# Large convolution on 8x16-pixel tiles: matrices spread on chip, no sums of pairs, x in rows of four channels

## Chip, cores and metric

One Trainium2 chip. One program runs on all 8 NeuronCores at the same time, each core with its own data. The metric is device time in microseconds (us), that of the slowest core. Engines: PE is TensorE, DVE VectorE, ACT ScalarE, POOL GpSimd, SP SyncE, which here issues nearly all DMAs. "L466" is a line of the kernel.

## The reference

Two blocks follow each other on x of 16 images, 96 channels, 56 x 56 pixels. Only the first half of the first block is touched by the change:

```python
# x normalized over channels at each pixel, then
def _dw_conv_bn(x, w, gamma, beta):           # one kernel per channel
    k = w.shape[-1]; p = k // 2
    y = conv_general_dilated(x, w, strides (1, 1), padding ((p, p), (p, p)), feature_group_count=C)
    mean, var = mean and var of y over batch and pixels, per channel
    return (y - mean) * rsqrt(var + EPS) * gamma + beta
out = _dw_conv_bn(x, w_large, ...)            # 31 x 31
out = out + _dw_conv_bn(x, w_small, ...)      # 5 x 5
```

It is added to x (x1). Behind it come a binarized FFN with quantization by groups of images, windowed attention, and a mixture of four experts. The batch statistics need all 16 images, so every core convolves all 16 images for all 96 channels; each core keeps only the six images (168 of 448 columns) of which it needs the result.

## The kernel before

**Stages, in order of time.** Stage 1, `norm_statistics`: mean and deviation over channels at each pixel, from x in 24 chunks of 4 channels, and the preparation of weights beside it. Stage 2, `convolve`: the two convolutions, channel by channel. Stage 3: `ffn_first`, `ffn_second`, `ffn_join`. Then attention and the experts.

**Layout of stage 2.** The 128 partitions hold two rows of an image: pixel w of the even row on partition w, of the odd row on partition 72 + w; 56 to 71 are zero. The 448 columns are 16 images times 28 pairs of rows. One TensorE product with a 128 x 128 band matrix of taps convolves along both rows for one distance between pairs of rows. A value is split in two halves of 16 bits, so each product is three (`three_products`: hi x hi, hi x lo, lo x hi; L466 to L468).

**Saving by sums.** The pairs are split into even and odd ones (`HALF_ROWS` = 14 each). The even pairs' result is Q + R, the odd ones' P - Q - R', where P is the product of the *sum* of an even and an odd pair with the sum of two matrices. So there are 9 shifts each for Q, R and P (`shifted`), on 176 to 224 columns and less, instead of four sets of as many. GpSimd adds the pairs (`add_pairs`, L433) and Q and R (`combine`, L441, L443), VectorE makes the odd pairs (`odd_pairs`, L582). The small convolution takes 5 products with their three halves.

**Matrices.** `taps` (two halves of 128 x 2952) is read from a line of padded taps in DRAM, partition p starting one element later than p - 1, so that every window of 128 columns is a band matrix. `sum_taps` (128 x 9 x 128 x 2) comes from a second array in DRAM that stage 1 makes (`taps_sums`). Both are loaded anew for each channel (`load_taps`), three channels ahead (`RING`); x itself is loaded by `load_channel`, two DMAs of 56 partitions for a channel, four ahead (`PLACES`).

**Order of work.** Each engine runs its list of steps for each channel with a lag, written by hand with `staggered`: in step s, VectorE does prepare(s-1), low_halves(s-1), odd_pairs(s-4), moments(s-5), finish(s-7), variance(s-6); ScalarE halves(s-1), finish(s-7), copy_qr(s-3), copy_small(s-3), deviation(s-6); TensorE convolve_channel(s-3) and then averages(s-5); SyncE loads x of channel c, then waits for the end of the convolution c-3 and loads the taps of c. Every wait is a semaphore; an engine that waits does nothing behind it.

## Time and profile before

| | |
|---|---|
| median of 3 runs | 2110.49 us (2070.3, 2110.49, 2154.91) |
| profiled execution, span of the slowest core (core 5) | 2072.7 us |
| spans of the 8 cores | 2034.9 to 2072.7 us |
| stage 1 (0 to 137 us) / stage 2 (137 to 1151 us) / rest | 137 / 1014 / 922 us |
| busy over the span: PE, DVE, ACT, POOL | 83%, 67%, 42%, 46% |
| moved by DMA | 269 MB, nearly all in stages 1 and 2 |

The span runs from the first to the last instruction of the profiled execution, which lies at the lower end of the timed runs. Busy shares are means over stages with different limits, so each stage is read by itself: in the rows below, a window shows each engine's busy time, the granted TensorE clock (1.00 is 2.4 GHz, half of it 1.2 GHz), the busy share of the 16 DMA engines and what they moved. A matmul's shown duration includes its passage through the array; the start-to-start distance is its price in a row of matmuls.

### The profile page before, as it was taken

What the parts mean: (1) busy time and instruction counts of PE and PEld (TensorE: products, weight loads), DVE (VectorE), ACT (ScalarE), POOL (GpSimd) and SP (SyncE); (2) the same over time, 40 slices, a digit from 0 to 9 for tenths busy, and PEclk for the clock granted to TensorE, in tenths of its full rate; (3) what the DMA queues carried; (4) which work ended last, traced back from release to release, by engine and by line L of the source; (5) the groups of instructions that cost most, each with busy time, mean ns of one, the idle gap of its engine ahead of it and who ended that gap; (6) DMA issues with size and microseconds to landing.
All of it is one profiled execution on the core that took longest, in us unless ns stands there. A gap on an engine that the chain in (4) does not pass through costs nothing. (4 is left out here: it accounts for less than half of the span.)

```text
span 2072.7 us, 43498 instructions; the slowest of 8 cores (2034.9 to 2072.7 us)
## 1 busy us (share of the span) xinstructions
PE 1718.5 (83%) x16602; PEld 1371.0 (66%) x16602; DVE 1392.1 (67%) x3307; ACT 864.5 (42%) x1487; POOL 946.7 (46%) x1178
## 2 busy tenths in 40 slices
PE   5668997998998999899889587673788888589998
PEld 2348887888888888888889353331466666465665
DVE  6964454556765655566556796676687878566887
ACT  2422222222222222222222464442677777457776
POOL 5732342344544444343434775886244444432333
PEclk9879999999999999999999798996788888758999
DMA  8898989999899889898894000000000000002121
GB/s 196 213 205 222 222 217 233 220 238 242 217 247 240 219 240 240 233 246 235 229 237 149 1 1 0 1 1 0 2 2 2 2 2 2 2 3 68 59 60 50
DMA packets 176144, 269.23 MB, mean 130 GB/s; under 512 B 13092, under 2 KB 147752, under 8 KB 175714
## 3 DMA queue, kind: packets, MB, share of 16 engines
q1 hardware_dynamic: 173432, 262.46, 49.2%
q10 hardware_dynamic: 2506, 3.99, 0.7%
q8 instruction: 133, 2.18, 0.4%
q14 instruction: 73, 0.60, 0.1%
HBM read 261.72 MB, written 4.69 MB: 129 GB/s over the span
## 5 line engine op out<-in xcount | busy, mean ns | idle before, releaser
L466 PE MATMUL p_qr_bank<-p_x_hi,taps 128*128 128x208 f16 (+5 forms) x1728 | 437.9, 260 | 16.0 <-DVE p_x_lo L574 16.0
L467 PE MATMUL p_qr_bank<-p_x_lo,taps 128*128 128x208 f16 (+5 forms) x1728 | 443.2, 260 | 0.0
L468 PE MATMUL p_qr_bank<-p_x_hi,taps 128*128 128x208 f16 (+5 forms) x1728 | 437.6, 260 | 0.0
L441 POOL TENSOR_TENSOR p_q_plus_r<-p_qr 128x224 f32<-128x224 f32 x96 | 61.5, 641 | 416.8 <-ACT p_qr L536 415.8
L564 DVE TENSOR_TENSOR p_cent<-x_c,pix_mean 128x448 f32<-128x448 f32 x96 | 68.0, 708 | 269.4 <-DMA x_c<-in_x_pix 269.3
L528 ACT ACTIVATE p_x_hi<-p_norm 128x448 f16<-128x448 f32 x96 | 55.4, 577 | 396.5 <-DVE p_norm L568 394.8
L466 PE MATMUL p_p_bank<-p_s_hi,sum_taps 128*128 128x176 f16 (+4 forms) x864 | 211.2, 247 | 0.0
L467 PE MATMUL p_p_bank<-p_s_lo,sum_taps 128*128 128x176 f16 (+4 forms) x864 | 210.1, 247 | 0.0
L468 PE MATMUL p_p_bank<-p_s_hi,sum_taps 128*128 128x176 f16 (+4 forms) x864 | 208.9, 247 | 0.0
L466 PEld LDWEIGHTS p_qr_bank<-p_x_hi,taps 128*128 128x128 f16 x1728 | 178.7, 103 | 21.3 <-issue 17.3
L1689 POOL TENSOR_TENSOR a_p_lo<-a_p_f,a_p_hi 128x384 f16<-128x384 f32 x128 | 114.2, 913 | 169.0 <-ACT a_p_f L1556 168.2
L468 PEld LDWEIGHTS p_qr_bank<-p_x_hi,taps 128*128 128x128 f16 x1728 | 175.5, 102 | 4.0
L467 PEld LDWEIGHTS p_qr_bank<-p_x_lo,taps 128*128 128x128 f16 x1728 | 174.1, 101 | 3.8
L553 ACT ACTIVATE p_small_part<-p_y_small,p_offset,p_gain 128x168 f32<-128x168 f32 x96 | 50.6, 527 | 282.0 <-DVE p_offset L624 282.0
L2140 DVE TENSOR_TENSOR m_h_lo<-m_h,m_h_hi 128x1176 f16<-128x1176 f32 x64 | 129.1, 2017 | 32.4 <-ACT m_h_hi L2130 32.4
L433 POOL TENSOR_TENSOR p_pair_sum<-p_norm 128x224 f32<-128x224 f32 x96 | 61.3, 639 | 175.0 <-DVE p_norm L568 174.9
L2160 POOL TENSOR_TENSOR x<-x,m_y 96x392 f32<-96x392 f32 x64 | 65.7, 1026 | 153.2 <-DVE m_y L2148 153.2
L466 PE MATMUL p_small<-p_x_hi,taps 128*128 128x208 f16 (+2 forms) x480 | 133.3, 278 | 0.0
L468 PE MATMUL p_small<-p_x_hi,taps 128*128 128x208 f16 (+2 forms) x480 | 132.9, 277 | 0.0
L467 PE MATMUL p_small<-p_x_lo,taps 128*128 128x208 f16 (+2 forms) x480 | 132.9, 277 | 0.0
L518 PE MATMUL p_means<-p_part,p_average 128*128 128x16 f32 x192 | 35.9, 263 | 100.9 <-DVE p_whole L598 98.6
L1063 POOL TENSOR_SCALAR f_h<-f_h 128x420 f32<-128x420 f32 x42 | 94.1, 2240 | 35.7 <-DVE f_h_hi L1024 35.7
(358 smaller groups left out, 5131.1 us busy)
## 6 DMA issues: line engine op xcount, KB each, us to landing
taps<-lines SPq DMA_DIRECT2D x192, 738.0 KB, 8.4
sum_taps<-sum_lines SPq DMA_DIRECT2D x96, 576.0 KB, 12.4
p_x_in<-in_x_pix SPq DMA_DIRECT2D x48, 392.0 KB
x_c<-in_x_pix SPq DMA_DIRECT2D x192, 98.0 KB
m_gates<-gates SPq DMA_DIRECT2D x16, 588.0 KB, 4.1
x<-in_x_rev SPq DMA_DIRECT2D x12, 672.0 KB, 15.4
out<-x SPq DMA_DIRECT2D x16, 147.0 KB, 3.3
a_index<-in_rel_index ACTq DMA_DIRECT2D x1, 1200.5 KB
```

Of the source, the lines that this page charges most:

```text
L433: pool.tensor_tensor(by_batch(pair_sum[:, v, :]), pairs[:, 0], pairs[:, 1], ALU.add).then_inc(paired, 1)
L441: pool.tensor_tensor(by_batch(q_plus_r[:, v, :]), q, r[:, :, 1:HALF_ROWS + 1], ALU.add).then_inc(qr_added, 1)
L466: pe.matmul(out, t_hi, hi, start=first, stop=False)
L467: pe.matmul(out, t_hi, lo, start=False, stop=False)
L468: return pe.matmul(out, t_lo, hi, start=False, stop=last)
L528: act.activation(x_hi[:, v, :], norm[:, v, :], ACT.Copy).then_inc(hi_made, 1)
L553: act.activation(small_part[:, v, :], y_small[:, c % KEPT, 0:SCOLS], ACT.Identity, scale=gain[:, v, 1:2], bias=offset[:, v, :]).then_inc(s ...
L564: dve.tensor_tensor(cent[:], x_c[:, u, :], pix_mean[:], ALU.subtract).then_inc(centred, 1)
L1063: pool.tensor_scalar(own(h, t % 2), own(h, t % 2), QMAX, None, ALU.min).then_inc(pool_clipped, 1)
L1689: pool.tensor_tensor(p_lo[:, u, bank].rearrange("p h q -> p (h q)"), p_f[:, u, bank], p_hi[:, u, bank].rearrange("p h q -> p (h q)"), ALU. ...
L2140: dve.tensor_tensor(h_lo[:, s % 4], h[:, u], h_hi[:, s % 4], ALU.subtract).then_inc(lo_made[u], 1)
L2160: pool.tensor_tensor(tile_of(T * i + v), tile_of(T * i + v), y[:, u, :], ALU.add).then_inc(added[u], 1)
```

## The change

- **Tiles.** For the large convolution the 128 partitions become a tile of 8 rows x 16 columns of pixels (partition 8c + r), the 448 columns 4 tiles across (`CBLOCKS`) x 7 down (`RBLOCKS`) x 16 images. A 31 x 31 kernel reaches one tile to either side (b = -1, 0, 1) and two up and down (a = -2 to 2): 15 block matrices (`BLOCK_SHIFTS`), each three products, over 4 - |b| times 7 - |a| times 16 columns. No sums of pairs, no even and odd.
- **Matrices.** The DRAM line holds the taps with a pitch of `STEP` = 48. A DMA brings 128 x 1920 for each half; the 15 matrices are written on chip by `spread_taps`: for each b one copy of 128 x 640 elements of 16 bits, whose source steps 48 elements (96 bytes). ScalarE copies the high half (`spread_high`), VectorE the low half (`spread_low`).
- **x to tiles.** The normalized x stays in the layout of two rows (`pix_x`), which the small convolution reads. For each pair of channels SyncE moves it to tiles (`tile_x`) with 8 DMAs from SBUF to SBUF, packets of 896 bytes. `tile_x` is cleared once.
- **y back to rows.** ScalarE copies the result out of PSUM in two parts (`copy_large`; the last tile's columns outside the image are set to zero by a scale), VectorE takes the moments there, and SyncE moves the six images that the core keeps back to two-row layout (`y_rows`) with 8 DMAs per channel, packets of 168 bytes. VectorE's last instruction of a channel reads from there.
- **Loads.** x arrives in rows of 4 channels on all 128 partitions, one DMA per chunk in stage 1 and one per pair of channels in stage 2 (`load_pair`); small taps come by a DMA of their own. Stage 1 no longer makes sums of taps nor clears x_in and x_c.
- **Order.** In step s VectorE does moments(s-5), spread_low(s-3), prepare(s-1), low_halves(s-1), finish(s-7), variance(s-6); ScalarE halves(s-1), spread_high(s-3), finish(s-7), copy_large(s-4), copy_small(s-4), deviation(s-6); TensorE convolve_channel(s-4), averages(s-5); SyncE small taps of s-2, taps of s, tiles of the pair that ends with s-1, x, rows of y of s-5. The new waits are in the diff.
- **After stage 2.** x1's columns now run through rows in natural order, so image tiles of the FFN are no longer cut in runs (`image_tile`).

```diff
+TR, TC = 8, 16
+RBLOCKS, CBLOCKS = HW // TR, 4
+BROW = RBLOCKS * B
+STEP = TC + TC + KL // 2 + 1
+LARGE_AT = TR * STEP + TC
+RUN = (KL + TR) * STEP + STEP
+LINE = RUN + (TR - 1) * STEP + TC
...
-def load_taps(sp, lines, sum_lines, channel_buffers, c):
...
+def load_taps(sp, lines, channel_buffers, c):
...
     for half in range(2):
-        sp.dma_start(taps[c % RING][:, half, :], bass.AP(lines.tensor, lines.offset + half * C * LINE + c * LINE,
-                                                         [[1, PIX], [1, RUN]])).then_inc(t_loaded[c % RING], 16)
-    sp.dma_start(sum_taps[c % RING][:].rearrange("p s m h -> p s (m h)"),
-                 bass.AP(sum_lines.tensor, sum_lines.offset + c * FAST * WINDOW * 2,
-                         [[2, PIX], [2 * WINDOW, FAST], [1, 2 * PIX]])).then_inc(t_loaded[c % RING], 16)
...
-def load_channel(sp, x_pix, channel_buffers, c):
...
+        sp.dma_start(taps[c % RING][:, half, :], bass.AP(lines.tensor, lines.offset + (half * C + c) * LINE,
+                                                         [[1, TC], [STEP, TR], [1, RUN]])).then_inc(t_loaded[c % RING], 16)
...
+def load_small_taps(sp, small_lines, channel_buffers, c):
...
+    sp.dma_start(small_taps[c % RING][:], bass.AP(small_lines.tensor, small_lines.offset + c * SMALL_LINE,
+                                                  [[1, PIX], [C * SMALL_LINE, 2], [1, SMALL_RUN]])).then_inc(small_loaded[c % RING], 16)
...
+def load_pair(sp, x_pix, channel_buffers, n):
...
+    first = 2 * n % PER_LOAD
+    sp.dma_start(x_c[:, n % PLACES], x_pix[2 * n // PER_LOAD, :, first:first + 2, :]).then_inc(x_loaded[n % PLACES], 16)
...
-                    sp.dma_start(x_in[PITCH * parity:PITCH * parity + HW, n % XRING],
-                                 x_pix[n * CH:(n + 1) * CH, HW * parity:HW * (parity + 1), :].rearrange("c p n -> p c n")
-                                 ).then_inc(x_loaded[n % XRING], 16)
...
+                sp.dma_start(x_in[:, n % XRING], x_pix[n]).then_inc(x_loaded[n % XRING], 16)
...
+            pool.memset(tile_x[:], 0.0).then_inc(tiles_set, 1)
...
-            def taps_sums():
...
+    BLOCK_SHIFTS = [(a, b) for b in (0, -1, 1) for a in (0, -1, 1, -2, 2)]
...
+        pix_x = sb("p2_pix_x", [PIX, RING, TR // 2, 2, 2, BROW], F16)
+        matrices = sb("p2_matrices", [PIX, 2, 2, 3, 5, PIX], F16)
...
+        y_rows = sb("p2_y_rows", [PIX, KEPT, TR // 2, SLOT_RUN])
...
+        def all_shifts(c, half, b):
+            whole = taps[c % RING][:, half, :]
+            return bass.AP(whole.tensor, whole.offset + TC * (b + 1), [list(whole.ap[0]), [STEP * TR, 5], [1, TC], [STEP, TR]])
+        def spread_taps(eng, c, half, act=None):
+            for b in (0, -1, 1):
+                to = matrices[:, c % 2, half, b + 1].rearrange("p a (c r) -> p a c r", r=TR)
+                if act is None:
+                    mm = eng.tensor_copy(to, all_shifts(c, half, b))
+                else:
+                    mm = eng.activation(to, all_shifts(c, half, b), act)
+            return mm
+        def turned_rows(c):
+            whole = y_rows[:, c % KEPT, TR // 2 - 1, :]
+            return bass.AP(whole.tensor, whole.offset, [list(whole.ap[0]), [-SLOT_RUN, TR // 2], [RBLOCKS, SLOTS], [1, RBLOCKS]])
...
+            def move_rows(c):
+                sp.wait_ge(y_copied, 2 * c + 2)
+                before(sp, large_done, c - KEPT + 1)
+                source, to = y[:, c % Y_KEPT, :], y_rows[:, c % KEPT, :, :]
+                per, per_to = Y_KEPT * COLS, KEPT * TR // 2 * SLOT_RUN
+                for j in range(CBLOCKS):
+                    cols = min(TC, HW - TC * j)
+                    for e in range(2):
+                        rows = bass.AP(source.tensor, source.offset + (TR * (TC - cols) + e) * per + j * BROW,
+                                       [[2 * per, cols * TR // 2], [1, SLOT_RUN]])
+                        place = PITCH * e + HW - TC * j - cols
+                        sp.dma_start(bass.AP(to.tensor, to.offset + place * per_to, [[per_to, cols], [SLOT_RUN, TR // 2], [1, SLOT_RUN]]),
+                                     rows).then_inc(y_moved[c % Y_KEPT], 16)
+            def move_to_tiles(c):
+                if c % 2 == 1:
+                    n = c // 2
+                    sp.wait_ge(lo_made, c + 1)
+                    before(sp, large_made, 2 * (n - RING) + 2)
+                    source, to = pix_x[:, n % RING, :, :, :, :], tile_x[:, n % RING, :, :, :, :]
+                    per, run = RING * 4 * COLS, 4 * BROW
+                    for j in range(CBLOCKS):
+                        cols = min(TC, HW - TC * j)
+                        for e in range(2):
+                            rows = bass.AP(source.tensor, source.offset + (PITCH * e + TC * j) * per, [[per, cols], [run, TR // 2], [1, run]])
+                            sp.dma_start(bass.AP(to.tensor, to.offset + e * per + j * run, [[2 * per, cols * TR // 2], [1, run]]),
+                                         rows).then_inc(x_moved[n % RING], 16)
+            def load_next(c):
+                if c % 2 == 1 and c // 2 + PLACES < C // 2:
+                    sp.wait_ge(centred, c + 1)
+                    load_pair(sp, x_pix, channel_buffers, c // 2 + PLACES)
+            def load_next_taps(c):
+                if c + RING < C:
+                    sp.wait_ge(hi_spread, c + 1)
+                    sp.wait_ge(lo_spread, c + 1)
+                    load_taps(sp, lines, channel_buffers, c + RING)
+            def load_next_small_taps(c):
+                if c % X1_CHUNK == 0:
                     n = c // X1_CHUNK
                     sp.dma_start(x1[:, n * X1_CHUNK:(n + 1) * X1_CHUNK, :], x_rev[n]).then_inc(x1_loaded[n % 2], 16)
                 if c == EXPERTS_LOADED:
                     experts.load(sp)
-                if c >= PLACES:
...
+                if c + RING < C:
+                    sp.wait_ge(conv_done, c + 1)
+                    load_small_taps(sp, small_lines, channel_buffers, c + RING)
...
+            sp.wait_ge(rows_cleared, 1)
+            sp.wait_ge(tiles_set, 1)
+            staggered(C, [(load_next_small_taps, MOMENTS), (load_next_taps, SPREAD), (move_to_tiles, PREPARE), (load_next, PREPARE),
+                          (move_rows, MOMENTS)])
...
-            def add_pairs(c):
...
-            def combine(c):
...
-            staggered(C, [(add_pairs, PREPARE), (combine, CONVOLVE), (join, FINISH), (add_squares, FINISH)])
+            staggered(C, [(join, FINISH), (add_squares, FINISH)])
...
             def convolve_channel(c):
-                v = c % RING
-                pe.wait_ge(t_loaded[v], 48 * (c // RING + 1))
+                n, v = c // 2, c % 2
+                pe.wait_ge(hi_spread, c + 1)
+                pe.wait_ge(lo_spread, c + 1)
+                pe.wait_ge(x_moved[n % RING], MOVES * 16 * (n // RING + 1))
+                before(pe, y_copied, c - 1, 2)
+                out = large[:, c % 2, 0:COLS].rearrange("p (j n) -> p j n", n=BROW)
+                hi, lo = (tile_x[:, n % RING, :, v, half, :] for half in range(2))
+                for k, (a, b) in enumerate(BLOCK_SHIFTS):
+                    cols = lambda s, t: t[:, max(0, s[1]):CBLOCKS + min(0, s[1]), max(0, s[0]) * B:(RBLOCKS + min(0, s[0])) * B]
+                    mm = three_products(cols((-a, -b), out), matrices[:, c % 2, 0, b + 1, a + 2, :], matrices[:, c % 2, 1, b + 1, a + 2, :],
+                                        cols((a, b), hi), cols((a, b), lo), k == 0, k == len(BLOCK_SHIFTS) - 1)
+                mm.then_inc(large_made, 1)
...
+                pe.wait_ge(small_loaded[c % RING], 16 * (c // RING + 1))
                 pe.wait_ge(hi_made, c + 1)
                 pe.wait_ge(lo_made, c + 1)
-                band = lambda at: (taps[v][:, 0, at:at + PIX], taps[v][:, 1, at:at + PIX])
...
+            def spread_high(c):
+                act.wait_ge(t_loaded[c % RING], 32 * (c // RING + 1))
+                before(act, large_made, c - 1)
+                spread_taps(act, c, 0, ACT.Copy).then_inc(hi_spread, 1)
+            def copy_large(c):
+                act.wait_ge(large_made, c + 1)
+                before(act, stats, c - Y_KEPT + 1, 3)
+                if c >= Y_KEPT:
+                    act.wait_ge(y_moved[c % Y_KEPT], MOVES * 16 * (c // Y_KEPT))
+                whole = (CBLOCKS - 1) * BROW
+                by_batch = lambda t: t.rearrange("p (j r b) -> p j b r", r=RBLOCKS, b=B)
+                by_row = lambda t: t.rearrange("p (j b r) -> p j b r", r=RBLOCKS, b=B)
+                act.activation(by_row(y[:, c % Y_KEPT, 0:whole]), by_batch(large[:, c % 2, 0:whole]), ACT.Copy).then_inc(y_copied, 1)
+                act.activation(y[:, c % Y_KEPT, whole:COLS].rearrange("p (b r) -> p b r", b=B),
+                               large[:, c % 2, whole:COLS].rearrange("p (r b) -> p b r", b=B),
+                               ACT.Identity, scale=in_tile[:, 0:1]).then_inc(y_copied, 1)
...
+            staggered(C, [(halves, PREPARE), (spread_high, SPREAD), (finish, FINISH), (copy_large, CONVOLVE), (copy_small, CONVOLVE),
+                          (deviation, VARIANCE)])
...
-            def odd_pairs(c):
...
+            def spread_low(c):
+                dve.wait_ge(t_loaded[c % RING], 32 * (c // RING + 1))
+                before(dve, large_made, c - 1)
+                spread_taps(dve, c, 1).then_inc(lo_spread, 1)
             def moments(c):
-                dve.wait_ge(odd_done, c + 1)
-                dve.wait_ge(even_done, c + 1)
+                dve.wait_ge(y_copied, 2 * c + 2)
...
+                dve.wait_ge(y_moved[c % Y_KEPT], MOVES * 16 * (c // Y_KEPT + 1))
+                dve.scalar_tensor_tensor(by_slot(x1[:, c, :]), turned_rows(c), gain[:, v, 0:1], by_slot(x1[:, c, :]),
                                          ALU.mult, ALU.add).then_inc(large_done, 1)
...
-            staggered(C, [(prepare, PREPARE), (low_halves, PREPARE), (odd_pairs, COMBINE), (moments, MOMENTS), (finish, FINISH), (variance, VARIANCE),
-                          (prepare_weights, 0)])
+            dve.tensor_reduce(in_tile[:], ident[:].rearrange("p (c r) -> p c r", r=TR)[:, CBLOCKS * TC - HW:TC, :], AX.XY,
+                              ALU.add).then_inc(tile_mask_made, 1)
+            staggered(C, [(moments, MOMENTS), (spread_low, SPREAD), (prepare, PREPARE), (low_halves, PREPARE), (finish, FINISH),
+                          (variance, VARIANCE), (prepare_weights, 0)])
```

## Rows read from the trace of the kernel before

**Rows 1.** windows of stage 1 and stage 2: us, engines, clock, DMA share, GB/s

```profile
0.00:137.00 137.00, 80.66 (x192) 36.10 (x192) 107.90 (x140) 45.86 (x29) 80.19 (x65) 0.89 0.88 205
137.00:1120.00 983.00, 885.43 (x9206) 835.65 (x9207) 563.28 (x1854) 242.69 (x559) 392.21 (x645) 0.96 0.90 232
```

**Rows 2.** page part 5, one instruction of DVE per channel

```profile
L564 DVE TENSOR_TENSOR p_cent<-x_c,pix_mean 128x448 f32<-128x448 f32 x96 | 68.0, 708 | 269.4 <-DMA x_c<-in_x_pix 269.3
```

**Rows 3.** one line's view, ScalarE's last operation of a channel

```profile
L553 ACT ACTIVATE p_small_part<-p_y_small,p_offset,p_gain x96: 526/527/529, 193.5 to 1150.7; 128x168 f32<-128x168 f32 x96
```

**Rows 4.** timeline of TensorE: start, duration, first and last matmuls of a channel

```profile
602.61 0.26 PE L466 MATMUL p_qr_bank<-p_x_hi,taps 128*128 128x224 f16 x1
...
607.36 0.35 PE L466 MATMUL p_small<-p_x_hi,taps 128*128 128x448 f16 x1
607.55 0.35 PE L467 MATMUL p_small<-p_x_lo,taps 128*128 128x448 f16 x1
...
611.30 0.23 PE L468 MATMUL p_p_bank<-p_s_hi,sum_taps 128*128 128x160 f16 x1
...
611.84 0.26 PE L466 MATMUL p_qr_bank<-p_x_hi,taps 128*128 128x224 f16 x1
```

**Rows 5.** page part 6, the DMAs of stage 2: count, KB each, us to landing

```profile
taps<-lines SPq DMA_DIRECT2D x192, 738.0 KB, 8.4
sum_taps<-sum_lines SPq DMA_DIRECT2D x96, 576.0 KB, 12.4
...
x_c<-in_x_pix SPq DMA_DIRECT2D x192, 98.0 KB
...
x<-in_x_rev SPq DMA_DIRECT2D x12, 672.0 KB, 15.4
out<-x SPq DMA_DIRECT2D x16, 147.0 KB, 3.3
```

**Rows 6.** one line's view, durations of SyncE's issue

```profile
L120 SPq DMA_DIRECT2D taps<-lines x192: 327/430/7986, 115.5 to 1111.7; - x192
...
L2084 SPq DMA_DIRECT2D out<-x x16: 316/322/323, 1890.4 to 2069.7; - x16
```

**Rows 7.** timeline of VectorE within one channel

```profile
608.87 0.62 DVE L590 BATCH_NORM_STATS2 p_part<-p_y 128x6 f32<-128x448 f32 x1
...
610.13 0.16 DVE L614 RECIPROCAL p_rdev<-p_dev 128x2 f32<-128x2 f32 x1
```

**Rows 8.** timeline of VectorE at stage 2's start

```profile
137.12 0.62 DVE L564 TENSOR_TENSOR p_cent<-x_c,pix_mean 128x448 f32<-128x448 f32 x1
...
139.11 0.63 DVE L574 TENSOR_TENSOR p_x_lo<-p_norm,p_x_hi 128x448 f16<-128x448 f32 x1 [0.71 <-ACT p_x_hi L528]
```

**Rows 9.** timeline of ScalarE in the same channel

```profile
602.27 0.54 ACT L536 ACTIVATE p_qr<-p_qr_bank 128x464 f32<-128x464 f32 x1
602.71 0.53 ACT L543 ACTIVATE p_y_small<-p_small 128x448 f32<-128x448 f32 x1
```

**Rows 10.** groups by line and shape, ScalarE in the whole run

```profile
L528 ACT ACTIVATE p_x_hi<-p_norm 128x448 f16<-128x448 f32 x96 | 55.4, 577 | 396.5 <-DVE p_norm L568 394.8 <-PE p_p_bank L468 1.8
...
L530 ACT ACTIVATE p_s_hi<-p_pair_sum 128x224 f16<-128x224 f32 x96 | 37.4, 390 | 64.8 <-POOL p_pair_sum L433 58.7
```

**Rows 11.** groups by line and shape, VectorE in the whole run

```profile
L288 DVE CAST p_sums_halves<-p_sums 96x2304 f16<-96x2304 f32 x1 | 2.3, 2343 | 0.0
...
L1746 DVE CAST w_hi<-m_first 98x1536 f16<-98x1536 f32 x1 | 0.9, 948 | 0.0
```

**Rows 12.** groups by line and shape, GpSimd in stage 3

```profile
L844 POOL TENSOR_TENSOR f_cent<-x,f_mean 128x384 f32<-128x384 f32 x42 | 36.6, 873 | 5.4 <-DVE f_mean L818 2.2
L851 POOL TENSOR_TENSOR f_norm<-f_cent,f_rstd 128x384 f32<-128x384 f32 x42 | 34.7, 826 | 11.2 <-PE f_back L873 9.8 <-DVE f_rstd L825 1.3
```

**Rows 13.** groups of VectorE in stage 1

```profile
L290 DVE TENSOR_TENSOR p_sums_halves<-p_sums,p_sums_halves 96x2304 f16<-96x2304 f32 x1 | 3.7, 3699 | 0.0
...
L262 DVE MEMSET p_x_in<- 128x1792 f32 x2 | 3.1, 1552 | 3.4 <-PEq L2167 3.1 <-issue 0.3
```

398 lines of the change are left out of this document (154 added, 244 removed).

## Prediction

> **What bounds the kernel now.** I read the windows first, by stage. Stage 2, the convolution, is 983 of 2073 us. In it TensorE is busy 90% of the time (885 us) at a granted clock of 0.96, and the DMA engines have a busy share of 0.90 at 232 GB/s. VectorE is at 57% (563 us), ScalarE at 25% [rows 1]. So two resources stand at nine tenths, and the next question is which of them ends last. The period of a channel comes from ScalarE's last operation on it: 95 periods between 193.5 and 1150.7 us, 10.08 us each [rows 3]. Against that stands one undisturbed channel on TensorE: its first matmul starts at 602.61, its last at 611.30, the next channel's first at 611.84, a period of 9.23 us with almost no gap [rows 4]. So 9.2 us is TensorE's own pace and 0.85 us per channel is lost on average. The loss has one name: VectorE's first instruction on a channel waits 269 us in all for the load of x, 2.8 us per channel [rows 2]. It waits because x queues behind the tap matrices: per channel the queue carries 2 x 738 + 576 + 2 x 98 + 672/8 = 2332 KB [rows 5], and its taps land 8.4 and 12.4 us after their issue. VectorE's lateness reaches TensorE at the small product of the averages, which stands behind the convolution in TensorE's order. TensorE first, DMA close behind it: both must fall for a gain, and nothing else may rise to 9 us.
>
> **TensorE.** Before: 96 matmuls over 3 x 6304 = 18,912 columns (9 products of even rows, 9 of odd, 9 of the sums, 5 of the small kernel, times three). After: 15 shifts over 16 x 29 x 10 = 4640 columns, and 448 + 336 + 96 + 336 + 96 = 1312 of the small kernel, times three: 60 matmuls, 17,856 columns. Before took about 8.75 us for its columns, 0.463 ns a column [rows 4]; the 448-column matmul started its successor after 0.19 us, 0.424 ns a column. After has mostly long matmuls (240 to 448 columns), so I take 0.43: 7.7 us, bounds 7.6 and 8.3. The averages and the gap round them stay at 611.84 - 611.30 less a matmul, 0.45 us. TensorE's floor is 8.15 us, bounds 8.05 and 8.75.
>
> **DMA.** Taps 2 x 480, small taps 208, x 224, x_rev 84, rows moved to tiles 196, rows of y moved back 74: 1746 KB, three quarters of before. At the rate of before (232 GB/s at share 0.90, thus 258 at full share) that is 6.9 us of a channel. The packets change too: 448 of 168 bytes and 224 of 896 bytes per channel are new, 1152 of 512 bytes go. I take 7 us, with 6 below and, if the smallest packets cost as much as the 512-byte ones, 8 above. In any case the wait for x of 0.85 us should go.
>
> **SyncE's queue.** It issues 5 DMAs per channel now and 15.6 after: 2 taps, 1 small, half an x, 4 of tiles (eight per pair), 8 of y, an eighth of x_rev. An issue takes 0.32 us at least and 0.43 in the median for taps [rows 6]: 12.5 x 0.33 + 3 x 0.43 = 5.4 us, at 0.43 throughout 6.7 us. Both are under the period. In its order a wait for spread_high holds the eight tile moves behind it: spread_high ends some 8 us into a step (0.6 + 1.3 + 2.0 + 1.3 + 0.6 + 1.9, the parts worked out below), two taps take 0.9 and the eight moves 2.8, so the last goes out near 12 us; their consumer starts two steps after, at 17.6 us. With 147 KB landing in 3.3 us in a quiet stage [rows 5] they arrive at about 15.5; with the 8.4 us of the loaded queue they'd be 3 us late once per pair. I count nothing here, and keep the loaded figure for a rival.
>
> **VectorE and ScalarE: the new ring.** Each engine works its orders strictly in turn, so the longest circle through both sets a floor. I follow it: VectorE's moments of a channel (608.87 to 610.13, 1.26 us [rows 7]); spread_low, three copies; cent and norm with their handover to ScalarE (137.12 to 139.11 less the 0.71 us in which ScalarE worked, 1.3 us [rows 8]); ScalarE's halves (0.6 with the handover); spread_high, three copies; finish (0.43, as operations of 0.53 follow each other 0.44 apart [rows 9]); copy_large in two parts (about 0.85); then the moments of the next channel wait for exactly that copy. Handovers add 0.2. Sum: 4.7 us plus six copies of 640 elements. **ScalarE's copy:** 448 elements take 577 ns and 224 take 390 [rows 10], so 203 + 0.835 x 640 = 738 ns, started 0.64 us apart. **VectorE's copy:** no row shows 16-bit to 16-bit with a stride of 96 bytes. Above lies the cast of 2304 elements with a strided result, 2343 ns or 1.02 ns each; below lies the contiguous cast of 1536 in 948 ns, 0.62 each [rows 11]. That gives 0.72 and 0.40 us. I take the upper, as its pattern is the strided one. The ring is then 4.7 + 3 x 0.72 + 3 x 0.64 = 8.8 us, and with the lower 7.8, under TensorE's 8.15. VectorE alone: 5.9 us busy now (563/95), less 0.7 for the sum and the odd rows, plus 2.0, is 7.2 us, with the 0.7 us it waits for ScalarE 7.9: not the bound, but near. GpSimd loses three of its seven operations and gains none. That a stride alone costs little is what GpSimd shows: reading x1 in runs of four and writing every 96th element took 873 ns, the contiguous product of the same size 826 [rows 12].
>
> The Trainium skill (VectorE: DVE Perf Modes, "What auto-detection actually checks") has a copy from SBUF to SBUF run at two elements a cycle when the outermost dimensions fit, without asking for a unit stride; by that the copy would be at the 0.40 us end, and the rival "TensorE" below would be the outcome. The Trainium skill (SBUF, State Buffer, "Door 1: The DMA port swizzle", its note on cachelines) speaks against the change: an access that goes to a new 16-byte line each time pays a penalty, and here every element does. [...]
>
> **Stage 1.** x comes in one DMA of 128 partitions per chunk instead of two of 56, and the DMA share is 0.88 in stage 1 [rows 1]. Bytes rise by a seventh, rows grow fourfold. VectorE, busy 108 of 137 us there [rows 1], loses the sums of taps (3.7 us, and 2.3 of the cast in rows 11) and the clearing of x_in (3.1) [rows 13]: 9 us in these rows, some 14 with the smaller ones beside them. GpSimd also loses two clearings and gains tile_x. I take 15 us off, bounds 5 and 30; what is late next is VectorE's and GpSimd's adding of squares.
>
> **Ends of stage 2, stage 3.** The first seven steps took 56.5 us (137 to 193.5). After: some 12 us until the first tiles are moved behind the first taps, then 3.5 channels of 8.8, is 43 plus a little: 10 us less. The drain gains two hops, moves and their landing: 3 us more. x2_copied and biased lose two small operations: nothing.
>
> **Sum.** 95 x (10.08 - 8.8) = 122; 122 + 10 + 15 - 3 = 144. The profiled execution's span is 2072.7 us, hardly above the lowest run (2070.3) and 38 under the median of 2110.5; 2073 - 144 = 1929. For the scatter that lifts the median I add a few us: 1935.
>
> **The rivals.**
> TensorE bounds. The copies on VectorE run at the lower price, the ring falls to 7.8, and the period is 8.15: 188 us in place of 122, about 1870. For it: the contiguous cast. Against: no strided row is as fast.
> The strided reads cost double (the slower outcome). Place: spread_low and spread_high; 1.37 and 1.17 us per copy, ring 4.7 + 4.1 + 3.5 = 12.3 us; 95 x 2.2 = 211 more, less 22 of the other terms: 2262. It decides from the point where a pair of copies takes 1.8 us together (1.36 forecast). Against: rows 12.
> SyncE's queue bounds. An issue lengthened to 0.64 us makes 10 us; the taps' longest was 8 us, when the queue was full [rows 6]. Late tile moves give the same, 3 us per pair: about 2030 to 2050. It decides at 8.8/15.6 = 0.56 us.
> The DMA load isn't lifted: small packets keep the share at 0.9, the period at 9.6 to 10, time 2020 to 2060.
>
> **How the numbers follow.** Ring 0.42, TensorE 0.24, SyncE's queue or late moves 0.13, DMA not lifted 0.11, double price 0.10. Faster or slower counts from 2%, about what a measurement of this kernel can tell from no change, so below 2068: the first two, and most of SyncE and DMA, 0.77; within it 0.13; slower 0.10. The range goes from the TensorE case with its stage 1 bound (1850) to a period of 9.9 us plus the scatter of 38 (2065); it leaves out the double price and the edges.
>
> **What would show it.** Right: a period of 8.5 to 9.1 us; VectorE's copies at 0.65 to 0.75 and ScalarE's at 0.74; TensorE's first matmul of a channel waiting for matrices or rows of spread_high some 0.5 us; DMA share 0.65 to 0.85; no long wait for x. Wrong: copies of over 0.9 us, tile moves on the list of what TensorE waits for, SyncE issuing without pause, or a TensorE column over 0.47 ns in tiles whose runs are cut by the shifts.

## The result, and the profile after

The changed kernel is slower: 2486.9 us in the median of 4 runs (2454.3 to 2494.3) against 2100.0 for the kernel before (2070.3 to 2154.9). The ratio is 1.191, 95% interval 1.179 to 1.203; it leaves out executions in which the cores of one die ran at a lower clock than the others. The profiled execution took 2454.3 us; its slowest core spans 2452.5 us, 379.8 more than before. The forecast was 1935 us, range 1850 to 2065: the time lies far outside it, on the other side.

First the windows of the two stages of the kernel after (us, then busy time and instructions of PE, weight loads, VectorE, ScalarE, GpSimd, then granted clock, DMA share, GB/s); they answer to [rows 1]:

```profile
0.00:118.20 118.20, 79.41 (x192) 36.87 (x192) 96.59 (x138) 45.86 (x29) 71.65 (x66) 0.93 0.84 246
118.20:1490.00 1371.80, 939.00 (x5764) 610.26 (x5764) 971.70 (x1949) 699.29 (x833) 180.10 (x363) 0.83 0.63 124
```

Stage 1 became 19 us shorter, stage 2 is 394 us longer. In it no resource is near full: TensorE 68% at a granted clock of 0.83, VectorE 71%, ScalarE 51%, the DMA engines 63%. Where nothing is full and the time is long, a ring of waits sets it. The same operation of ScalarE as in [rows 3], now at L574, gives the period:

```profile
L574 ACT ACTIVATE p_small_part<-p_y_small,p_offset,p_gain x96: 669/675/699, 186.2 to 1525.8; 128x168 f32<-128x168 f32 x96
```

(1525.8 - 186.2) / 95 = 14.10 us in the mean, where [rows 3] had 10.08; in the steady part, away from both ends, it is 14.65. The whole difference by this operation: its first comes 7.3 us earlier (186.2 for 193.5), 95 periods take 382.4 us more, and what follows the last takes 4.7 more (926.7 for 922.0). Together: 379.8.

What the engines do and what they wait for is in the page's costliest groups (busy us, mean ns, then idle time before them and its releaser):

```profile
L485 PE MATMUL p_large<-tile_x,p_matrices 128*128 128x240 f16 (+5 forms) x1440 | 506.7, 352 | 258.1 <-ACT p_matrices L374 258.1
...
L374 ACT ACTIVATE p_matrices<-taps 128x640 f16<-128x640 f16 x288 | 495.0, 1782 | 0.0
L372 DVE COPY p_matrices<-taps 128x640 f16<-128x640 f16 x288 | 484.6, 1735 | 0.0
L536 ACT ACTIVATE p_pix_x<-p_norm 128x448 f16<-128x448 f32 x96 | 55.4, 577 | 674.8 <-DVE p_norm L592 669.0
...
L610 DVE BATCH_NORM_STATS2 p_part<-p_y 128x6 f32<-128x448 f32 x96 | 60.2, 627 | 304.5 <-ACT p_y L554 300.9
```

The two copies L372 and L374 are the new work: 1735 and 1782 ns each, where the forecast had 720 and 738. ScalarE waits 669 us for VectorE's `norm`, VectorE 301 us for ScalarE's `p_y`, and TensorE 258 us for ScalarE's matrices: each waits for another, none for the DMA; the 269 us for x of [rows 2] are gone. The timeline of one channel shows the circle, first VectorE (start us, duration, instruction, wait):

```profile
817.67 0.63 DVE L610 BATCH_NORM_STATS2 p_part<-p_y 128x6 f32<-128x448 f32 x1 [3.27 <-ACT p_y L554]
...
819.24 5.05 DVE L372 COPY p_matrices<-taps 128x640 f16<-128x640 f16 x3
824.20 0.61 DVE L588 TENSOR_TENSOR p_cent<-x_c,pix_mean 128x448 f32<-128x448 f32 x1
824.85 0.63 DVE L592 TENSOR_TENSOR p_norm<-p_cent,pix_rstd 128x448 f32<-128x448 f32 x1
...
832.33 0.63 DVE L610 BATCH_NORM_STATS2 p_part<-p_y 128x6 f32<-128x448 f32 x1 [3.27 <-ACT p_y L554]
```

then ScalarE:

```profile
825.51 0.58 ACT L536 ACTIVATE p_pix_x<-p_norm 128x448 f16<-128x448 f32 x1 [7.16 <-DVE p_norm L592]
825.99 5.15 ACT L374 ACTIVATE p_matrices<-taps 128x640 f16<-128x640 f16 x3
831.05 0.67 ACT L574 ACTIVATE p_small_part<-p_y_small,p_offset,p_gain 128x168 f32<-128x168 f32 x1
831.62 0.43 ACT L553 ACTIVATE p_y<-p_large 128x336 f32<-128x336 f32 x1
831.95 0.35 ACT L554 ACTIVATE p_y<-p_large,p_in_tile 128x112 f32<-128x112 f32 x1
```

From start to start: moments 1.57, VectorE's copies 4.96, sub and mul with the handover 1.31, half 0.48, ScalarE's copies 5.06, small part 0.57, the two copies out of PSUM with their handover 0.71: 14.66 us, the whole period. Ten of it are the six copies, 4.64 the rest.

TensorE waits in every turn and comes back at half its clock. Its row in the same channel:

```profile
801.89 0.56 PE L485 MATMUL p_large<-tile_x,p_matrices 128*128 128x448 f16 x1 [2.28 <-ACT p_matrices L374]
...
804.91 0.47 PE L485 MATMUL p_large<-tile_x,p_matrices 128*128 128x320 f16 x1
805.18 0.47 PE L486 MATMUL p_large<-tile_x,p_matrices 128*128 128x320 f16 x1
...
805.67 0.30 PE L485 MATMUL p_large<-tile_x,p_matrices 128*128 128x320 f16 x1
805.81 0.30 PE L486 MATMUL p_large<-tile_x,p_matrices 128*128 128x320 f16 x1
```

320 columns take 0.27 us until 805.2 and 0.14 us from 805.7 on: 1.2 GHz behind the idle time, then 2.4. The 3.6 us from 801.9 to 805.5 would have been 1.8 at full clock, so some 1.8 us per channel are lost. They lie in the shadow of the ring: the channel's last product ends at 811.5 us, and ScalarE fetches the result at 816.97.

SyncE's queue (first issue, time for all of the row):

```profile
816.52 1.21 SPq L119 DMA_DIRECT2D taps<-lines  x2
817.83 5.47 SPq L413 DMA_DIRECT2D tile_x<-p_pix_x  x8
...
824.00 5.09 SPq L398 DMA_DIRECT2D p_y_rows<-p_y  x8
```

An issue of a move takes 0.64 to 0.68 us, not the 0.33 taken from [rows 6]: 15.6 issues, at 0.55 to 0.68 us, are 10 us per channel. Here this is hidden too.

### The profile page after: what moved, and what is told of

Its sections match the earlier page's. It is cut to its first block and busy times, and to the rows that moved or that the text cites. A ratio compares the mean times of both kernels' runs of the same rounds, so it can differ in the third digit from the quotient of the medians.

```text
span 2452.5 us, 37879 instructions; the slowest of 8 cores (2443.2 to 2452.5 us)
## 1 busy us (share of the span) xinstructions
PE 1782.3 (73%) x13146; PEld 1149.6 (47%) x13146; DVE 1798.6 (73%) x3396; ACT 1335.1 (54%) x1771; POOL 722.6 (29%) x890
## 3 DMA queue, kind: packets, MB, share of 16 engines
q8 instruction: 106, 1.74, 0.3%
## 5 line engine op out<-in xcount | busy, mean ns | idle before, releaser
L485 PE MATMUL p_large<-tile_x,p_matrices 128*128 128x240 f16 (+5 forms) x1440 | 506.7, 352 | 258.1 <-ACT p_matrices L374 258.1
L486 PE MATMUL p_large<-tile_x,p_matrices 128*128 128x240 f16 (+5 forms) x1440 | 504.8, 351 | 0.0
L487 PE MATMUL p_large<-tile_x,p_matrices 128*128 128x240 f16 (+5 forms) x1440 | 500.4, 348 | 0.0
L374 ACT ACTIVATE p_matrices<-taps 128x640 f16<-128x640 f16 x288 | 495.0, 1782 | 0.0
L372 DVE COPY p_matrices<-taps 128x640 f16<-128x640 f16 x288 | 484.6, 1735 | 0.0
L536 ACT ACTIVATE p_pix_x<-p_norm 128x448 f16<-128x448 f32 x96 | 55.4, 577 | 674.8 <-DVE p_norm L592 669.0
L468 POOL TENSOR_TENSOR x<-x,p_small_part 128x168 f32<-128x168 f32 x96 | 51.8, 540 | 1208.8 <-ACT p_small_part L574 1208.8
L485 PEld LDWEIGHTS p_large<-tile_x,p_matrices 128*128 128x128 f16 x1440 | 162.6, 113 | 355.6 <-ACT p_matrices L374 267.7
L610 DVE BATCH_NORM_STATS2 p_part<-p_y 128x6 f32<-128x448 f32 x96 | 60.2, 627 | 304.5 <-ACT p_y L554 300.9
L487 PEld LDWEIGHTS p_large<-tile_x,p_matrices 128*128 128x128 f16 x1440 | 163.5, 114 | 89.6 <-issue 40.6
L486 PEld LDWEIGHTS p_large<-tile_x,p_matrices 128*128 128x128 f16 x1440 | 162.2, 113 | 86.0 <-issue 43.1
L526 PE MATMUL p_means<-p_part,p_average 128*128 128x16 f32 x192 | 36.2, 264 | 188.1 <-DVE p_whole L619 188.1
L486 PE MATMUL p_small<-p_pix_x,small_taps 128*128 128x336 f16 (+2 forms) x480 | 132.1, 275 | 0.0
L485 PE MATMUL p_small<-p_pix_x,small_taps 128*128 128x336 f16 (+2 forms) x480 | 124.6, 275 | 0.0
L487 PE MATMUL p_small<-p_pix_x,small_taps 128*128 128x336 f16 (+2 forms) x480 | 117.1, 275 | 0.0
L598 DVE TENSOR_TENSOR p_pix_x<-p_norm,p_pix_x 128x448 f16<-128x448 f32 x96 | 60.0, 625 | 68.1 <-ACT p_pix_x L536 66.0
L1003 ACT ACTIVATE f_h<-f_y,f_scale 128x1344 f32<-128x1344 f32 x42 | 57.9, 1381 | 76.3 <-POOL f_h_lo L1061 59.2
## 6 DMA issues: line engine op xcount, KB each, us to landing
p_y_rows<-p_y SPq DMA_DIRECT2D x576, 10.5 KB
```

Of the source, the lines that this page charges most:

```text
L372: mm = eng.tensor_copy(to, all_shifts(c, half, b))
L374: mm = eng.activation(to, all_shifts(c, half, b), act)
L485: pe.matmul(out, t_hi, hi, start=first, stop=False)
L486: pe.matmul(out, t_hi, lo, start=False, stop=False)
L487: return pe.matmul(out, t_lo, hi, start=False, stop=last)
L526: pe.matmul(means[:, 0:16], average[:], part[:], start=True, stop=True).then_inc(averaged, 1)
```

## The experiments

### 1. The copies without their stride

```diff
+        def unit_run(c, half, b):
+            return taps[c % RING][:, half, 640 * (b + 1):640 * (b + 2)]
...
-                    mm = eng.tensor_copy(to, all_shifts(c, half, b))
+                    mm = eng.tensor_copy(to, unit_run(c, half, b))
```

and the same for ScalarE in the first kernel; in the second only VectorE's copies. The values of the matrices that are copied so are not the taps.

> All six copies of a channel read 640 elements with step one (the matrices' values are then not the taps'; nothing else is changed). Theory 1, the step of 96 bytes is what a copy costs: copies fall from 1.7 us to about 0.4 us on VectorE and 0.64 us on ScalarE, the ring through both engines to 4.4 + 1.2 + 1.9 = 7.6 us, and it no longer binds. What is late next by this theory is SyncE, whose 15.6 issues of a channel take 10.0 us in the profile of after: period 10.0 us, time about 2452 - 95 x 4.6 = 2010 us. Theory 2, TensorE is next (as the prediction had it): period 8.2 us, 1840 us. Theory 3, the copies are slow for their place or size, not for the step: no change, 2450 us.

> Only VectorE's three copies read with step one (values of the low half are then not the taps'), ScalarE's stay as they are. Ring theory (both engines' copies lie on one circle and add): period 4.4 + 3 x 0.4 + 5.16 = 10.8 us, time about 2085 us. Theory of loads (each engine alone, VectorE being the fullest at 73%): VectorE falls away and ScalarE alone has 7.5 us of work, so SyncE's 10.0 us is the period, 2010 us.

Measured: 2102.8 us with both, 2112.3 with VectorE's alone, where the kernel before took 2092.2 on the same chip. The copies of the first kernel, then its wait table between 400 and 900 us (us in total, times, longest), then SyncE:

```profile
L377 ACT ACTIVATE p_matrices<-taps 128x640 f16<-128x640 f16 x288 | 189.6, 722 | 0.0
L375 DVE COPY p_matrices<-taps 128x640 f16<-128x640 f16 x288 | 76.4, 322 | 0.0
```

```profile
PE p_large L488 <- DMA tile_x<-p_pix_x: 90.0, 20, 8.2
```

```profile
704.92 1.22 SPq L119 DMA_DIRECT2D taps<-lines  x2
706.23 5.56 SPq L401 DMA_DIRECT2D p_y_rows<-p_y  x8
711.84 0.56 SPq L126 DMA_DIRECT2D small_taps<-small_lines  x1
712.50 1.21 SPq L119 DMA_DIRECT2D taps<-lines  x2
713.81 5.26 SPq L416 DMA_DIRECT2D tile_x<-p_pix_x  x8
```

The strided pattern costs 1.41 us of VectorE's 1.74 and 1.06 of ScalarE's 1.78. (The new source is one flat run of 640 elements; the old one has 5 x 16 runs of 8. What the short runs cost by themselves isn't split off here.) Without it the period falls from 14.10 to 10.66 us and the time by 350. What is late next is SyncE: it issues without a pause, and TensorE waits for the tiles. The moves to tiles go out once per pair of channels, and so one channel of a pair mostly takes TensorE's 7.8 us and the other 9 to 19. The place was expected, the size not: the queue was put at 10.0 us and the time at 2010.

With VectorE's stride alone removed, the ring should give 4.64 + 3 x 0.27 (its copies follow each other so) + 5.06 = 10.5 us. Most channels take 10.4, and the mean is 10.69 (10.8 expected), since in some the tiles come late: ring and queue lie close together there.

### 2. The price by the step

One copy with a step of 4 bytes, one of 16, one of 32, on each engine, in place of 96:

```diff
+        def stepped(c, half, step):
...
+            return bass.AP(whole.tensor, whole.offset, [list(whole.ap[0]), [128, 5], [1, TC], [step, TR]])
...
+                eng.tensor_copy(to[1], stepped(c, half, 2))
+                eng.tensor_copy(to[0], stepped(c, half, 8))
+                mm = eng.tensor_copy(to[2], stepped(c, half, 16))
```

> The three copies of each half read 640 elements at three different steps, 4, 16 and 32 bytes in runs of 8 (values are then not the taps'), in the order middle, left, right matrix. Theory 1 in its form 'a new 16-byte line for each element costs': 4 bytes stays at the price of step one (0.4 to 0.7 us on VectorE, 0.64 on ScalarE), 16 and 32 bytes both cost the full 1.7 us; period 4.4 + 0.6 + 3.4 + 0.7 + 3.4 = 12.5 us. Form 'the price grows with the step': 16 bytes lies clearly under 32 bytes and 32 under 1.7 us.

Measured: 2141.5 us, a period of 10.68. Groups by line: L375 and L379 step 4 bytes, L376 and L380 16, L377 and L381 32:

```profile
L381 ACT ACTIVATE p_matrices<-taps 128x640 f16<-128x640 f16 x96 | 129.1, 1345 | 0.0
L380 ACT ACTIVATE p_matrices<-taps 128x640 f16<-128x640 f16 x96 | 125.6, 1308 | 0.0
L377 DVE COPY p_matrices<-taps 128x640 f16<-128x640 f16 x96 | 124.5, 1297 | 0.0
L376 DVE COPY p_matrices<-taps 128x640 f16<-128x640 f16 x96 | 121.9, 1270 | 0.0
L375 DVE COPY p_matrices<-taps 128x640 f16<-128x640 f16 x96 | 77.6, 808 | 0.0
L379 ACT ACTIVATE p_matrices<-taps 128x640 f16<-128x640 f16 x96 | 69.2, 720 | 0.0
```

One flat run (experiment 1): 0.32 us on VectorE, 0.72 on ScalarE. A step of 4 bytes, in runs of 8: 0.81 and 0.72; ScalarE loses nothing. A step of 16 or 32 bytes: about 1.3 on both. 96 bytes: 1.74 and 1.78. From 4 to 32 bytes only the step differs, so it makes these differences; at 96 bytes the five blocks also lie 768 bytes apart and not 256. The price rises between 4 and 16 bytes, and once more between 32 and 96; the runs don't show why. Neither expectation held: 16 bytes do not cost the full price yet, and 16 and 32 cost nearly the same.

### 3. The stride on the side of the writes

The same copy in another order of its loops: it reads runs of 16 elements and writes them 16 bytes apart.

```diff
-                to = matrices[:, c % 2, half, b + 1].rearrange("p a (c r) -> p a c r", r=TR)
+                to = matrices[:, c % 2, half, b + 1].rearrange("p a (c r) -> p a r c", r=TR)
...
+                rows = bass.AP(whole.tensor, whole.offset + TC * (b + 1), [list(whole.ap[0]), [STEP * TR, 5], [STEP, TR], [1, TC]])
```

> The same copies in another order of elements: reads in runs of 16 neighbours, writes 16 bytes apart; the result is unchanged. If only the reading pays, a copy falls to 0.7 us on VectorE and 0.64 on ScalarE, the ring to 8.5 us, SyncE's 10.0 us is the period and the time about 2010 us, faster than before. If a write to a new line pays as well, copies stay near 1.7 us and the time at 2450 us.

Measured: 3123.3 us.

```profile
L374 DVE COPY p_matrices<-taps 128x640 f16<-128x640 f16 x288 | 835.0, 3157 | 0.0
L376 ACT ACTIVATE p_matrices<-taps 128x640 f16<-128x640 f16 x288 | 834.4, 3226 | 0.0
```

Writing 2 bytes every 16 costs 3.16 and 3.23 us, almost twice what reading them every 96 costs, and more than either expectation had. In a row such copies follow each other 2.8 and 2.7 us apart, so that the ring gives 4.6 + 8.4 + 8.2 = 21.2 us; a steady channel takes 21.5, the mean is 20.6. The change had picked the cheaper of the two orders.

### 4. The ring and the queue, each opened alone

First VectorE's list reordered, so that its copies come last in the step; then, in the order of the change, the moves of y issued from GpSimd's queue (`move_rows` goes there from SyncE's list); then both.

```diff
-            staggered(C, [(moments, MOMENTS), (spread_low, SPREAD), (prepare, PREPARE), (low_halves, PREPARE), (finish, FINISH),
-                          (variance, VARIANCE), (prepare_weights, 0)])
+            staggered(C, [(moments, MOMENTS), (prepare, PREPARE), (low_halves, PREPARE), (finish, FINISH), (variance, VARIANCE),
+                          (spread_low, SPREAD), (prepare_weights, 0)])
```

```diff
-                          (move_rows, MOMENTS)])
...
-            staggered(C, [(join, FINISH), (add_squares, FINISH)])
+            staggered(C, [(move_rows, MOMENTS), (join, FINISH), (add_squares, FINISH)])
```

> The copies keep their 96-byte reads and their 1.74 and 1.78 us; only VectorE's list of a step is reordered, so that its three copies come last, behind the moments, the sub and mul of the next channel, the low halves and the finish. Theory 1 (the period of 14.65 us is the ring moments, VectorE's copies, sub and mul, ScalarE's half, ScalarE's copies, PSUM copies): with the reorder the two engines' copies lie side by side, and 14.65 falls toward VectorE's own work, 0.73 x 14.65 = 10.7 us and its waits, so 11 to 12 us and a time of 2454 - 95 x 3 = 2120 to 2200. SyncE's queue, which closed at 10.7 us in the runs with unit reads, is the floor, 2110. Rival (the engines' summed work or contention between the two engines' reads sets the period, not their order): 14 to 14.7 us, 2390 to 2460, and the copies would grow longer when they overlap.

> The changed kernel with its strided copies and its order, only the eight moves of y issued from GpSimd's queue. Theory 1 (the ring of 14.65 us through both engines' copies sets the period; SyncE's 10 us of issues lie under it): nothing comes of it, 14.4 to 14.8 us a channel, 2440 to 2490. Rival (SyncE's late issues are what holds the channel up): the period falls by some us, as it fell by 2 us with unit steps, to a time of 2260 to 2300.

> VectorE's copies last in its step and the moves of y from GpSimd's queue; results unchanged. Theory: with the reorder VectorE is full, 5.06 us of copies and 5.95 us of the rest, 11.0 us a channel in most channels and 11.3 in the mean, the rest being channels held up by SyncE; without those 11.0 to 11.1 us, 2144 - 95 x 0.25 = 2115 to 2125. Rival (both the queue and VectorE close together at 11 us, and VectorE's own work grows shorter when the queue no longer holds it): 10.3 us, 2045 to 2060.

Measured: reorder 2143.7 us (before 2098.0 there), moves alone 2458.3, both 2132.4 (before 2082.4 for these two). The reorder alone, with every copy at its full price, brings 311 us back. The moves alone bring nothing, 14.11 us a channel. The copies stayed as long as they were (1743 and 1782 ns) and only their order changed. So the ring of 14.65 is shown, and the queue lies under it. After the reorder VectorE is the full one, in the window from 130 to 1100 us:

```profile
130.00:1100.00 970.00, 751.57 (x5310) 523.05 (x5311) 858.55 (x1786) 644.54 (x764) 164.48 (x328) 0.91 0.74 160
```

858.55 of 970 us, and most channels take 11.0 us: 5.0 of copies, 5.3 of other work, 0.7 of waiting for the half. The queue's relief takes the mean from 11.04 to 10.91 us, against 11.0 to 11.1 expected; the 11 us between the two times are less than the 16 by which the kernel before differed between the same two chips.

### 5. TensorE's pace, with stride and queue both out of the way

Unit-step copies and the moves of y on GpSimd's queue.

> As the first run with unit-step copies on both engines (2103 us, period 10.66 us; the matrices do not hold the taps, so the values of the large convolution are left out), but the eight moves of y are issued from GpSimd's queue. Theory: at 10.66 us SyncE's issuing bounds, 15.6 issues of 0.65 us; without eight of them it needs 5 us, and the period falls to TensorE's 8.2 to 9 us: 2103 - 95 x 1.7 to 2.4 = 1875 to 1945. Rival: the transfers themselves bound (busy share .74, waits on the tiles' moves): the period stays at 10 to 10.7 and the time within 2040 to 2105.

Measured: 1907.4 us, against 2098.0. First a window well inside stage 2, then three matmuls of 448 columns, two of them the first of neighbouring channels, then the issues on GpSimd:

```profile
300.00:900.00 600.00, 557.06 (x4324) 405.75 (x4323) 436.67 (x1473) 310.13 (x626) 437.38 (x831) 0.98 0.94 211
```

```profile
819.71 0.35 PE L488 MATMUL p_large<-tile_x,p_matrices 128*128 128x448 f16 x1 [1.37 <-DMA tile_x<-p_pix_x]
819.90 0.35 PE L489 MATMUL p_large<-tile_x,p_matrices 128*128 128x448 f16 x1
...
827.50 0.35 PE L488 MATMUL p_large<-tile_x,p_matrices 128*128 128x448 f16 x1
```

```profile
L464 POOL DMA_DIRECT2D p_y_rows<-p_y x768 | 410.4, 542 | 67.7 <-ACT p_y L557 64.6
```

TensorE at full clock needs 827.50 - 819.71 = 7.79 us per channel, and the mean period is 8.57, as tiles still come late now and then. In the window the DMA engines are busy 0.94 of the time, as near full as TensorE with 557 of 600 us. With unit-step copies and this queue the kernel is some 190 us faster than the one before, 18 of them in stage 1: what makes the block matrices is what stands in the way. Moving 8 issues of 0.65 us off SyncE was worth 195 us here, and nothing in the change as it stands.

### 6. Sharing the copies out

Copies by ScalarE, VectorE and GpSimd, all results unchanged. This is the kernel in which GpSimd makes one copy:

```diff
+        def spread_taps(eng, c, half, act=None, shifts=(0, -1, 1)):
...
+            for b in shifts:
...
+            def spread_last(c):
+                pool.wait_ge(t_loaded[c % RING], 32 * (c // RING + 1))
+                before(pool, large_made, c - 1)
+                spread_taps(pool, c, 1, shifts=(1,)).then_inc(pool_spread, 1)
```

> The order of the run before last, and the block matrices of one column shift (b = 1, both halves) copied by GpSimd, so two copies each on VectorE, ScalarE and GpSimd; results unchanged. VectorE loses 1.74 us and ScalarE 1.78 us a channel. If GpSimd's copy takes up to 4 us, it fits beside its 4.3 us of joins, and the period is SyncE's 10.7 us: 2110 to 2130. If GpSimd's strided copy costs 5 us or more, 4.3 + 10 = 14.3 us of GpSimd set the period: 2420 or slower.

> As the run before it, with ScalarE making three of the six copies, VectorE two and GpSimd one, placed first in GpSimd's step; results unchanged. VectorE's channel is then 5.95 + 2 x 1.74 = 9.4 us, ScalarE's 2.8 + 5.2 = 8.0, GpSimd's 4.3 of issues + 2.1 of joins + 1.8 = 8.2, TensorE's 8.2 at full clock. Theory: VectorE's sum bounds, 9.4 to 9.8 us: 2144 - 95 x (11.3 - 9.6) = 1965 to 2000, faster than the kernel before. Rival (a ring over two steps through GpSimd's copy, as with the three engines' run at 12.1 us, or GpSimd's port shared with VectorE): 10.5 us or more, 2070 or slower.

> ScalarE copies first in its step (ahead of the half of x) and makes four of the six copies, VectorE two, last in its step; the moves of y on GpSimd's queue; results unchanged. Theory: no ring goes through both engines' copies any more, and the fuller engine sets the period, ScalarE 4 x 1.78 + 2.95 = 10.1 us or VectorE 5.95 + 3.5 = 9.4: 10.1 to 10.4 us a channel, 2132 - 95 x 0.9 = 2030 to 2050 against 2082 to 2100 of the kernel before, faster by 2 to 3%. Rival (TensorE's waits or the transfers hold the channel, whatever the engines' order): 11 us and 2110 to 2145.

> The shares of the run before last (ScalarE three, VectorE two, GpSimd one copy), with ScalarE's copies first in its step; results unchanged. Theory: the 11.3 us of that run were a ring y's PSUM copy, moments, sub and mul (held 1.46 us by GpSimd's copy), half, ScalarE's three copies, small part; with the copies ahead of the wait for the half, VectorE's 9.4 us plus the 1.46 us where GpSimd's copy holds it bound: 9.5 to 10.9, middle 10.2 us, 2145 - 95 x 1.1 = 2030 to 2060. Rival (the period was not that ring): 11.3 us and 2140.

> The four-and-two kernel with one more change of order: VectorE does finish and variance ahead of the low halves, so that ScalarE's wait of 1.62 us for the offset, which went copies, half, low half, reciprocal to offset, has its work done beside ScalarE's copies; results unchanged. Theory (11.9 us was ScalarE's 10.1 plus this wait and the small steps): 10.1 to 10.5 us a channel, 2200 - 95 x 1.6 = 2035 to 2065. Rival (TensorE, which waits 4 us every channel or second channel for the matrices and then runs at half clock, holds it): 11 us or more, 2110 or slower.

> The same change of order in the kernel with shares three, two and one. Its periods went 10.2 and 11.8 to 13.5 us by turns. Theory: without the wait ScalarE has 8.3 us, VectorE 9.4 and where GpSimd's copy holds it up to 10.9: 9.6 to 10.4 us, 2163 - 95 x 1.5 = 2000 to 2045. Rival (TensorE's waits and clock hold it): 11 us or more, 2110 or slower.

| copies ScalarE/VectorE/GpSimd, order | period, us | time, us | before, us |
|---|---|---|---|
| 3/3/0, VectorE's last, moves on SyncE | 11.04 | 2143.7 | 2098.0 |
| 3/3/0, VectorE's last, moves on GpSimd | 10.91 | 2132.4 | 2082.4 |
| 2/2/2, GpSimd's last, moves on SyncE | 11.87 | 2211.5 | 2098.0 |
| 3/2/1, GpSimd's first, moves on GpSimd | 11.03 | 2145.3 | 2082.4 |
| 4/2/0, ScalarE's first as well | 11.59 | 2201.8 | 2088.4 |
| 3/2/1, ScalarE's first as well | 11.20 | 2163.1 | 2088.4 |
| 4/2/0, finish and variance ahead of low halves | 10.77 | 2124.9 | 2078.8 |
| 3/2/1, finish and variance ahead of low halves | 9.86 | 2035.4 | 2078.8 |

The strided copy costs GpSimd 1.8 us like the others:

```profile
L372 POOL COPY p_matrices<-taps 128x640 f16<-128x640 f16 x192 | 341.6, 1809 | 18.3 <-PE p_large L494 18.2
```

Five of the six expectations were missed, all on the slow side (the first 3/2/1 kernel came out where its rival was): each had been worked out from the sum of one engine's work, and a wait was added to it. In the 2/2/2 kernel GpSimd copies behind a join that waits for VectorE's finish. That could close a circle over two steps; no run took it away alone. In the first 3/2/1 kernel VectorE's product (626 ns elsewhere) lasts 2.08 us, past the end of GpSimd's copy:

```profile
700.44 2.25 POOL L372 COPY p_matrices<-taps 128x640 f16<-128x640 f16 x1
701.09 2.08 DVE L599 TENSOR_TENSOR p_norm<-p_cent,pix_rstd 128x448 f32<-128x448 f32 x1
```

and the circle through ScalarE's three copies is still there: 4.64 + 5.06 + 1.46 = 11.2 us, where most of its channels take 11.3. ScalarE's copies put first take that circle away, but the period stays (11.20 for 11.03). Another wait has appeared, in the 4/2/0 kernel as well: half after copies, low half after half, offset after low half. In the 4/2/0 kernel:

```profile
700.94 0.62 DVE L599 TENSOR_TENSOR p_pix_x<-p_norm,p_pix_x 128x448 f16<-128x448 f32 x1 [4.22 <-ACT p_pix_x L536]
...
702.46 0.69 ACT L575 ACTIVATE p_small_part<-p_y_small,p_offset,p_gain 128x168 f32<-128x168 f32 x1 [1.62 <-DVE p_offset L646]
```

ScalarE's work is 9.3 us a channel (10.1 had been reckoned). With these 1.62 us, and 2.05 us of waiting for TensorE in every other channel, it makes the 11.9 us from one fetched result to the next. Finish ahead of the low halves takes the wait for the offset away, as expected, and this order of VectorE's list is all that changed in each pair of kernels: 11.59 to 10.77 us, and 11.20 to 9.86. The last kernel then has its steps of 8.5 us and others of 10 to 14, in which ScalarE waits for TensorE, and TensorE, before that, for VectorE's copies:

```profile
710.93 0.35 PE L491 MATMUL p_large<-tile_x,p_matrices 128*128 128x448 f16 x1 [2.52 <-DVE p_matrices L372]
...
718.72 0.45 ACT L560 ACTIVATE p_y<-p_large 128x336 f32<-128x336 f32 x1 [3.54 <-PE p_large L493]
```

It is a little faster than the kernel before, with all strided copies kept: ratio 0.981, 95% interval 0.975 to 0.986; whether by the 2% from which the forecast counts a change is not decided. It is 18% faster than the change as made. The last 4/2/0 kernel is slower than the one before by about the same, 1.024 (1.017 to 1.030). From one fetched result to the next it takes 10.2 us and 11.5 or 12.5 by turns; ScalarE's own work is 9.1, the rest waits for TensorE.

### 7. x in rows of four channels alone

The kernel before with this part of the change only:

```diff
-                for parity in range(2):
-                    sp.dma_start(x_in[PITCH * parity:PITCH * parity + HW, n % XRING],
-                                 x_pix[n * CH:(n + 1) * CH, HW * parity:HW * (parity + 1), :].rearrange("c p n -> p c n")
-                                 ).then_inc(x_loaded[n % XRING], 16)
+                sp.dma_start(x_in[:, n % XRING], x_pix[n]).then_inc(x_loaded[n % XRING], 16)
...
-    for parity in range(2):
-        sp.dma_start(x_c[PITCH * parity:PITCH * parity + HW, c % PLACES, :],
-                     x_pix[c, HW * parity:HW * (parity + 1), :]).then_inc(x_loaded[c % PLACES], 16)
+    sp.dma_start(x_c[:, c % PLACES, :], x_pix[c // PER_LOAD, :, c % PER_LOAD, :]).then_inc(x_loaded[c % PLACES], 16)
```

> The kernel before with one part of the change alone: x in rows of four channels, padded to 128 partitions (one DMA a chunk in stage 1, one a channel in stage 2, no clearing of those buffers). Stage 2 keeps its period of 10.08 us, set by other things. Theory: the part of stage 1 that belongs to x, 14 to 20 us, comes as a gain: 2092 - 17 = 2070 to 2080. Rival: stage 1 is set by the sums of the tap lines, which stay here, and nothing comes of it: 2085 to 2095.

> The kernel before with x in rows of four channels alone, timed in three rounds. Theory: stage 1 as the one look showed it, 3 to 15 us shorter and no more, since the sums of the tap lines stay in it: 2070 to 2090 against about 2090, within 1%. The rest of what stage 1 gained in the changed kernel belongs to the sums and lines that it drops.

Measured: 2083.6 us in the profiled execution at first, beside 2098.0; in the timed comparison a ratio of 1.004, interval 1.000 to 1.007 (2097.1 and 2088.4 us). Its stage 1 ends at 135.4 us in the later profile, 137.1 before, 118.2 in the change. So of the 19 us that the change gains in stage 1, two (three in the first profile, 133.9) belong to the layout of x by itself, not the 14 to 20 expected. The other 17 go with the sums of taps and their lines, or with both together; that was not split further. Nothing of the two is left in the time. The period of stage 2 was expected to stay at 10.08 us and was 10.23 in the first profile and 10.36 in the later one; whether the layout does that or scatter between executions is open.

## Why the prediction was wrong

**The step that failed** is the price of the strided copy, "VectorE and ScalarE: the new ring". The forecast put 0.72 us for VectorE and 0.64 for ScalarE; measured 1.735 and 1.782, 1.65 and 1.69 from start to start. In its own formula, 4.7 + 3 x 1.65 + 3 x 1.69 = 14.7, and the steady channel took 14.65. So the ring, its seven links and the rest of 4.7 us (4.64) were right, and the term for the copies was not: the main case put them at 4.1 us of 8.8, and they took 10.0 of 14.65. The bounds were wrong too, and that is the graver part: for VectorE 0.40 to 0.72. The upper one came from a cast whose *result* has 2-byte elements 4 bytes apart ([rows 11]), and ScalarE's from contiguous rows ([rows 10]) with no upper bound at all. (By that cast's 1.02 ns an element, 640 elements are 0.65 us; the 0.07 more in 0.72 have no working in the forecast.) Neither row steps further than 4 bytes. [Rows 12], which let "a stride alone costs little" stand, read in runs of four on GpSimd, at 826/384 = 2.15 ns an element even without the stride: at that pace a slower read need not show. Experiment 2 measured it: 1.3 us at 16 bytes, 1.74 at 96.

The rival "the strided reads cost double" had the right place and the right sign, and its point of decision (a pair of copies of 1.8 us) was passed at 3.5. Its price of 1.37 and 1.17 was too low as well, and a chance of 0.10 far too small for the one unmeasured operation that enters the period six times. Two sums beside it are off by a little: 95 x (10.08 - 8.15) is 183 and not 188, and the range's upper end by its own terms is 2073 - 17 - 22 + 38 = 2072 and not 2065. Neither bears on the outcome.

The rule on cachelines that the forecast cited from the Trainium skill (SBUF — State Buffer, "Door 1: The DMA port swizzle") held: this case's 16-byte step costs 1.27 us against 0.81 at 4 bytes. The forecast read the rule of the Trainium skill (VectorE: DVE Perf Modes, "What auto-detection actually checks") as two elements a cycle without a unit stride, and so as its 0.40 us end. The copy did not come out so: 0.81 us with a step of 4 bytes, 1.735 with 96. Whether the condition on the outermost dimensions was met in the instructions as issued, no run shows.

The Trainium skill has a number for a near access, which the forecast did not weigh: Vector Engine (DVE) Microarchitecture Reference, "Measured stream behaviour on trn2", gives 2.50 ns per column where both sources of an operation, or its destination, step 24 words (96 bytes) at every 4-byte element, and 75 ns per instruction. An estimate from it, carried over to one source of 2-byte elements, is 640 x 2.50 + 75 = 1.68 us; this case's trace comes near with 1.735.

**SyncE's queue.** Forecast 5.4 us per channel at 0.33 us per move; measured 10 us at 0.65. The shortest issue of one kind of DMA in [rows 6] (327 ns, its median being 430) and the median of another (322) were carried to a third kind, SBUF to SBUF with two-level rows. The rival's price of an issue (0.64 us, 10 us a channel) was right and its time of 2030 to 2050 too low: experiment 1, where only the strided pattern is gone, gave 10.66 us and 2103. The queue would have set the time had the copies been cheap. Even the main case's copies would thus not have given 1935.

**TensorE.** Columns 7.7 us and floor 8.15, at least 8.05: experiment 5 has 7.79 from channel to channel at full clock, with the averages, which take 0.20 us of it and not 0.45. That term was slightly high. The clock in the change itself, 0.83 for 0.96, was not forecast; it goes with TensorE's idle time, 258.1 us for the matrices and 188.1 for the averages, 4.6 us per channel.

**DMA.** Forecast 7 us of busy time per channel, 8 at most, from 258 GB/s at full share. Between 300 and 900 us the change moves 125 GB/s at a share of 0.62, experiment 5 211 at 0.94: 202 and 224 GB/s at full share, and so 8.9 and 8.0 us for the 1746 KB of a channel. So this term was too low by 1 to 2 us, and in experiment 5 the DMA engines, with 8.0 us, were as full as TensorE with its 7.79. The strided copies are not the reason for the 8.9: the reordered kernel of experiment 4 has all of them and 160 GB/s at 0.73, 219 at full share. The reason is open. The wait for x is gone, as forecast.

**Stage 1 and the ends.** Stage 1: 15 forecast, 19 measured. Start of stage 2: 56.4 us before to the first small part, 68.0 after, 12 longer and not 10 shorter, since these first steps run through the same dear copies: with unit-step copies (experiment 1) it is 44.0, from 119.3 to 163.3 us. Drain and the rest: 3 more forecast, 4.7 measured. So 122 + 10 + 15 - 3 became -382 - 12 + 19 - 5 = -380.

## What to carry to other kernels

When a circle through two engines sets the period, an operation that it passes six times needs a price from a row with the same element size and the same step on the same side, or a bound that reaches to the dearest access that any row shows; a stride is not a detail of a copy. Ask first whether the order of the list makes the circle: one moved stage brought back 311 of 380 us here with every copy at full price, and each circle opened shows the next one, which the sum of an engine's work doesn't hold. Count the issues per period by a row of the same kind of DMA, as a queue at 0.65 us an issue can be full before its bytes are: in experiment 1 SyncE issued without a pause at a DMA share of 0.74.

## What the runs showed of the hardware

- A copy of 640 2-byte elements by the step of its read: VectorE 0.32 us (one flat run), 0.81 (4 bytes, from here on in runs of 8), 1.27 (16), 1.30 (32), 1.74 (96); ScalarE 0.72, 0.72, 1.31, 1.35, 1.78; GpSimd 1.81 at 96. Writes 16 bytes apart from reads in runs of 16: 3.16 on VectorE, 3.23 on ScalarE.
- VectorE's product of two SBUF inputs, started 0.65 us behind GpSimd's copy, lasted until 0.48 us after that copy's end: 2.08 us for 0.63. The Trainium skill (SBUF — State Buffer, "SBUF: two separate sides") has the pair of ports that the two share as an exclusive lock, and this row agrees with it.
- An issue of a small SBUF-to-SBUF move took SyncE 0.65 us and GpSimd 0.54 us of its own time.
- TensorE, which waits 2.3 us for the matrices and as long again for the averages in each channel of the change, came back at 1.2 GHz: 320 columns in 0.27 us and not the 0.14 of later in the same channel.
- The same bytes per channel moved at 202 to 224 GB/s at full share, with packets of 168 and 896 bytes among them, where the kernel before, without these, moved 259 (233 at 0.90).
